# A decoder layer on one core: zeros multiplied in TensorE's waits, table clearing on ScalarE's queue, four dispatches between weightings

## The chip, the core and the metric

One core of one Trainium2 chip runs the whole program. Its engines are TensorE (PE in the rows, its weight loads PEld), VectorE (DVE), ScalarE (ACT), GpSimd (POOL) and SyncE (SP); each runs its own instructions in order and they meet through semaphores. SPq and ACTq mark DMA issues on SyncE and ScalarE. The metric is the time of one execution on the device in microseconds, lower is better; several executions are given with their median.

## The reference, cut to what matters

A decoder layer with three parts, each ended by a residual sum and a layer norm, for 4 batches of 512 tokens of 256 channels:

```
x = layernorm(x + linear_attention(x))       # 16 heads of 16, gated q and k, elu + 1, normalizer
x = layernorm(x + window_attention(x, ctx))  # 16 heads; each token sees 3 rows of its context, with rope
x = layernorm(x + mixture(x))                # 64 experts, 8 per token, chosen in 4 of 8 groups, plus a shared one
```

In the mixture every token goes through eight of 64 small gated networks (256 to 176 to 256), weighted by the gate's scores, and all go through the shared one.

## The kernel before, in words

The attention part works on four batches in a pipeline that is written out by hand. `body(c, a, b)` emits one pass for each engine: `inputs` are the steps that project batch c, `first` those of the first attention and its norm for batch a, `second` those of the window attention, its norm, the gate and the shared network for batch b. `batches` calls it as `body(0, None, None)`, `body(1, 0, None)` (the setup pass: it also multiplies weights together in `products_qk`, `products_vo` and `products_sum`), a loop of two passes `body(b + 2, b + 1, b)`, then `body(None, 3, 2)` and `body(None, None, 3)`, which is `alone`. The order of the calls in `body` is the order of an engine's instructions, and each call waits on counting semaphores for the steps that it needs. PSUM's eight banks are S0 to S3 and X0 to X3.

In a pass the window attention of batch b goes like this. TensorE makes queries (L658), VectorE the scores from them (L1314), then the maximum (lg, L1335), ScalarE the exponential (ex, L1056), VectorE the attention weights `at` (L1342). POOL and VectorE each weigh one of two rows per tile (`weigh`, L1786 and L1349) into p2 and p1, VectorE adds them into cl (`latents`, L1357), TensorE transposes cl (L679) and multiplies by wo (L688). Behind its four weightings POOL has `keys` (kcs) and `residual` (xb) of batch a; VectorE needs xb for `project` (x1p, L1288). On ScalarE, `project_in` copies out the gate (L1005) and the values; VectorE's `gated` (L1260) waits for that gate, and TensorE's `context` for the values.

The gate's choice gives each token eight slots in a table in DRAM, `expert_rows`, of 64 experts; `dispatch` on POOL writes a batch there with 32 indirect DMAs (L1795), one for each tile of 128 tokens and choice, at the end of the pass. The row blocks of the experts are padded: the first 128 rows of each expert's region are rows that point to a spare row, written once from `pad`, a tile of 128 x 321 in SBUF (10.3 MB in DRAM), and two of the three copies of the result table `acc` are cleared once from `zero` (2 MB each). SyncE issues these three DMAs, behind the loads of ctxT and of x for batch 1 (0.5 MB each) and ahead of its loop, in which the next load of xT is the first step.

When all batches are done, the expert part loads blocks of 128 rows (xg, L475 on SyncE), transposes them (L893), multiplies (L900, L913, L920) and adds the results into `acc` with indirect DMAs (L1845).

Of the kernel before, what the change touches and what calls it, by code (L numbers as in the profile page):

```python
# [36 lines left out]
P = 128  # L37
# [33 lines left out]
def decoder_layer(nc, a_in):  # L71
    ctx = ExitStack()
    with ctx:
# [276 lines left out]
        def _(sp):  # L350
# [73 lines left out]
            def sums(b):  # L424

                for t in range(NT):
# [8 lines left out]
            sp.dma_start(rows.rearrange("(e r) c -> r e c", e=E)[0:P],  # L435
                         pad[:].unsqueeze(1).broadcast_to([P, E, XW])).then_inc(st_pad, 16)
            for i in range(1, NACC):
                sp.dma_start(acc[i][0:B * S, :].rearrange("(t p) c -> p t c", p=P),
                             zero[:, 0:C].unsqueeze(1).broadcast_to([P, B * NT, C])).then_inc(st_pad, 16)
# [71 lines left out]
        def _(pe):  # L511
            mm, tr = nc.tensor.matmul, nc.tensor.transpose

# [252 lines left out]
            def alone(b):  # L766

                queries(b, 2, first_in_X=2)
                ranks_read(b)
                for t in tiles(FIRST):  # L770
                    latents(b, t, alone_in)
                queries(b, 3, range(0, 2), 2)
                values(b, 0, alone_in)
                queries(b, 3, range(2, H2 // HG), 2)
                values(b, 1, alone_in)
                transpose_x2(b, FIRST, alone_in)
                logits(b, FIRST, alone_in)
                scored(b, 4)
                shared_up(b, 0)
                latents(b, 2, alone_in)  # L780
                logits_read(b, FIRST)
                values(b, 2, alone_in, range(0, 5))
                ranks(b, FIRST, X2)
                values(b, 2, alone_in, range(5, H2 // 2))
                latents(b, 3, alone_in)
                latents_read(b)
                values(b, 3, alone_in)
                ranks_read(b, FIRST)
                shared_hidden(b, 0)
                transpose_x2(b, REST, alone_in)  # L790
                logits(b, REST, alone_in)
                shared_up(b, 1)
                shared_down(b, 0, FIRST)
                ranks(b, REST)
                logits_read(b, REST)
                counts(b)
                shared_hidden(b, 1)
                block_sums(b)
                shared_up(b, 2)
                shared_down(b, 1)  # L800
                shared_hidden(b, 2)
                shared_up(b, 3)
                shared_down(b, 2)
                shared_hidden(b, 3)
                shared_down(b, 3)

            def body(c, a, b):
# [20 lines left out]
                if setup:  # L828
                    products_qk()
                second(latents, 0)  # L830
# [13 lines left out]
                second(values, 2)  # L844
                first(transpose_x1)
# [3 lines left out]
                if setup:  # L849
                    products_vo(1)  # L850
# [28 lines left out]
            pe.wait_ge(sm["dv_end"], CREDIT + 2)  # L879
            pe.wait_ge(sm["dv_acc"], B * NT + CREDIT)  # L880
# [61 lines left out]
            place = places(slots)  # L942
            transpose_rows((0, 1), 0, False)
# [21 lines left out]
        def _(act):  # L965
# [143 lines left out]
            def body(c, a, b):  # L1109
# [43 lines left out]
                if setup:  # L1153
                    products_sum()
                second(shared_down, 3)

# [520 lines left out]
        def _(po):  # L1677
# [111 lines left out]
            def dispatch(b, ts=ALL, choices=range(TOPK)):  # L1789
                po.wait_ge(sm["dv_stg"], n(b, NT, ts.stop))  # L1790
                po.wait_ge(sm["dv_slot"], n(b, NT, ts.stop))
                hold()
# [18 lines left out]
            def body(c, a, b):  # L1811
# [5 lines left out]
                for t in range(NT):  # L1817
                    second(weigh, t)
                first(keys)
# [10 lines left out]
                second(dispatch, ALL if c is not None else FIRST)  # L1830
# [4 lines left out]
            batches(po, body)  # L1835
# [103 lines left out]
```

## Time and profile before

| | |
|---|---|
| three runs | 974.85, 972.27, 970.64 us; median 972.27 |
| the profiled execution | 978.03 us, its span 976.2 us |
| busy, share of the span | TensorE 84%, weight loads 59%, VectorE 53%, ScalarE 30%, POOL 55% |
| mean granted clock of TensorE | 0.919 |
| DMA | 149.38 MB, mean 153 GB/s |

A granted clock of 1.00 is 2.4 GHz and 0.50 is 1.2 GHz. The busy shares are means over stages with different limits, so the rows further on are taken from single stretches of the span. Up to about 505 us the attention part runs, then the experts until about 940.

### The profile page before, as it was taken

How to read it: one execution, taken by the hardware profiler on the slowest of the kernel's cores; microseconds unless marked ns; L12 is line 12 of the kernel's file. 1: busy time of each engine (PE TensorE's matmuls, PEld its weight loads, DVE VectorE, ACT ScalarE, POOL GpSimd, SP SyncE). 2: the span in 40 equal slices, each digit the busy share in tenths (PEclk: the TensorE clock that was granted, in tenths of full speed). 3: DMA queues.
4: the chain of work that ended last, by engine and by line, in shares of the span. 5: the costliest groups of instructions: out<-in, count | busy, mean ns of one | idle time of the engine just before them, and what ended most of it. 6: DMA issues, size and time to landing. Idle time of an engine off the chain costs nothing.

```text
span 976.2 us, 16912 instructions
## 1 busy us (share of the span) xinstructions
PE 819.1 (84%) x3643; PEld 573.9 (59%) x3644; DVE 519.8 (53%) x2625; ACT 296.3 (30%) x763; POOL 535.8 (55%) x512
## 2 busy tenths in 40 slices
PE   5869789897989498577659999999999998999940
PEld 2544456555755475355437777777677775777730
DVE  2255775797579848965713343343334342434326
ACT  2332132213321211011124444444344442444413
POOL 1430086377737763853735666666466654565644
PEclk9979898998999699877779999999899998999985
DMA  8659712240313126720346789988789897688767
GB/s 240 159 158 270 243 33 76 75 159 34 101 45 140 54 66 248 244 95 27 131 128 110 139 187 214 222 195 201 178 181 209 179 196 174 131 181 172 119 155 251
DMA packets 109648, 149.38 MB, mean 153 GB/s; under 512 B 14304, under 2 KB 89033, under 8 KB 109417
## 3 DMA queue, kind: packets, MB, share of 16 engines
q1 hardware_dynamic: 78025, 102.36, 36.3%
q0 software_dynamic: 31008, 46.09, 24.4%
q10 hardware_dynamic: 576, 0.52, 0.2%
q8 instruction: 11, 0.18, 0.1%
q14 instruction: 28, 0.23, 0.1%
HBM read 83.94 MB, written 64.99 MB: 153 GB/s over the span
## 4 chain that ended last, share of the span: by engine, by line
PE 50%; DVE 17%; issue 14%; POOL 8%; DMA 5%; SPq 4%; ACT 1%; ACTq 0%; DVEq 0%; POOLq 0%
PE bank L900 16%; PE bank L920 13%; POOL expert_rows L1795 5%; PE bank L688 4%; DVE p L1314 3%; DMA xg<-expert_rows 3%; PE bank L893 3%; PE bank L913 3%; PE bank L570 3%; PE bank L679 2%; DVE cl L1357 1%; PE bank L629 1%; DVE g L1390 1%; DMA fc<-acc 1%; PE bank L705 1%
## 5 line engine op out<-in xcount | busy, mean ns | idle before, releaser
L1845 POOL DMA_INDIRECT acc<-ye,tw x164 | 255.8, 1560 | 184.6 <-ACT ye L1176 119.5
L900 PE MATMUL bank<-wgu,xgT 128*128 x672 | 216.4, 466 | 0.0
L1795 POOL DMA_INDIRECT expert_rows<-stg,slot x128 | 125.7, 982 | 96.6 <-DVE slot L1434 57.9
L920 PE MATMUL bank<-wd,hT 88*128 x656 | 158.5, 385 | 0.0
L900 PEld LDWEIGHTS bank<-wgu,xgT 128*128 128x128 f32 x672 | 123.3, 194 | 55.1 <-issue 3.0
L920 PEld LDWEIGHTS bank<-wd,hT 88*128 88x128 f32 x656 | 120.0, 193 | 13.7
L1625 DVE TENSOR_TENSOR hh<-sg,bank 128x176 f32<-128x176 f32 x166 | 56.0, 337 | 131.0 <-ACT sg L1169 131.0
L1630 DVE COPY hT<-bank 88x256 f32<-88x256 f32 x166 | 62.6, 415 | 106.1 <-PE bank L913 106.0
L1314 DVE CUSTOM_DVE_ANT_0 p<-bank,dj 128x128 f32<-128x128 f32 x496 | 106.4, 285 | 10.4 <-PE bank L658 10.3
L1169 ACT ACTIVATE sg<-bank 128x176 f32<-128x176 f32 x166 | 52.6, 317 | 170.5 <-PE bank L900 170.5
L1176 ACT ACTIVATE ye<-bank,tw 128x256 f32<-128x256 f32 x164 | 77.4, 473 | 72.2 <-PE bank L920 37.2
L570 PE MATMUL bank<-wcat,xT 128*128 128x512 f32 x128 | 63.9, 635 | 12.4 <-ACT wkc L975 6.4
L1786 POOL TENSOR_TENSOR p<-at,dj 128x1024 f32<-128x1024 f32 x16 | 36.1, 2269 | 65.7 <-DVE at L1342 58.2
L893 PE MATMUL bank<-ident,xg 128*128 128x128 f32 x336 | 53.4, 278 | 18.2 <-DMA xg<-expert_rows 18.0
L893 PEld LDWEIGHTS bank<-ident,xg 128*128 128x128 f32 x336 | 41.7, 142 | 43.7 <-DMA xg<-expert_rows 23.2
L688 PE MATMUL bank<-wo,cT 128*128 128x256 f32 x256 | 60.6, 391 | 2.7 <-issue 1.4
L1164 ACT ACTIVATE xgT<-bank 128x256 f32<-128x256 f32 x168 | 56.1, 381 | 17.2 <-PE bank L893 17.1
L658 PE MATMUL bank<-mabs,qcT 96*128 96x512 f32 x112 | 54.9, 616 | 5.1 <-DVE ac L1446 2.8
L688 PEld LDWEIGHTS bank<-wo,cT 128*128 128x128 f32 x256 | 49.1, 197 | 11.0 <-issue 3.0
L679 PE MATMUL bank<-ident,cl 128*128 128x128 f32 x128 | 22.9, 338 | 35.8 <-DVE cl L1357 34.3
L913 PE MATMUL bank<-ident,hh 128*88 128x128 f32 x332 | 51.1, 275 | 0.1
L570 PEld LDWEIGHTS bank<-wcat,xT 128*128 128x128 f32 x128 | 24.5, 206 | 41.9 <-issue 39.4
(247 smaller groups left out, 1076.1 us busy)
## 6 DMA issues: line engine op xcount, KB each, us to landing
xg<-expert_rows SPq DMA_DIRECT2D x170, 160.5 KB, 2.4
wgu<-in_wgu SPq DMA_DIRECT2D x48, 352.0 KB
expert_rows<-pad SPq DMA_DIRECT2D x1, 10272.0 KB, 44.5
wd<-in_wd SPq DMA_DIRECT2D x48, 176.0 KB
wgu<-in_wgu SPq DMA_DIRECT2D x1, 5632.0 KB
acc<-zero SPq DMA_DIRECT2D x2, 2048.0 KB, 34.6
key_table<-kcs SPq DMA_DIRECT2D x12, 256.0 KB
wd<-in_wd SPq DMA_DIRECT2D x1, 2816.0 KB
```

The costliest lines, as they stand in the source:

```text
L570: last = mm(bk[:, :], xT[:, k, t * P:(t + 1) * P], wcat[:, k, w0:w0 + 2 * C], start=(k == 0), stop=(bk is ab and k == KC - 1))
L688: mm(use[3][:, 0:C], cT[t % 2][:, i, :], wo2[:, i, :], start=(i == 0), stop=False)
L893: last = tr(bank[2 + u % 2][:, k * P:(k + 1) * P], xg[u][:, k * P:(k + 1) * P], ident[:])
L900: last = mm(bank[u % 2][:, 0:2 * I_R], xgT[u][:, k, :], wgu[:, place[u], k, :].rearrange("p o i -> p (o i)"), start=(k == 0), stop=(k == K ...
L913: last = tr(bank[4 + u % 2][0:IH, i * P:(i + 1) * P], hh[u % 2][:, i * IH:(i + 1) * IH], ident[:])
L920: last = mm(bank[6 + u % 2][:, 0:C], hT[u % 2][:, i, :], wd[:, place[u], i, :].rearrange("p o c -> p (o c)"), start=(i == 0), stop=(i == 1))
L1164: f(xgT[u][:], bank[2 + u % 2][:, 0:C].rearrange("p (k t) -> p k t", k=KC), ACT.Copy).then_inc(me["ac_xT"][u], 1)
L1176: f(ye[u][:], bank[6 + u % 2][:, 0:C], ACT.Copy, scale=tw[u][:, 1:2]).then_inc(me["ac_y"][u], 1)
L1314: last = v.tensor_tensor_reduce(out=out[:, g % 2, 2 * h + j, :], in0=(use or (X0, X1, X2, X3)[g])[:, h * KD:(h + 1) * KD], in1=dj[:, t, j, :],
L1630: v.tensor_copy(hT[u % 2][:], bank[4 + u % 2][0:IH, 0:2 * P].rearrange("p (i t) -> p i t", i=2)).then_inc(me["dv_hT"][u], 1)
L1795: g.indirect_dma_start(rows, bass.IndirectOffsetOnAxis(ap=slot[:, t, i:i + 1], axis=0), stg[:, t, :], None).then_inc(disp if t < NT // 2 e ...
L1845: g.indirect_dma_start(acc_all, bass.IndirectOffsetOnAxis(ap=tw[u][:, 0:1].bitcast(I32), axis=0), ye[u][:], None, compute_op=ALU.add).then ...
```

## The change

Five edits. (1) A helper `keep_warm` multiplies the identity by a tile of zeros into a bank that is free then; it is called in the passes (8 products, or 16 where c is None), five times in `alone` (15, 7, 6, 4, 4), in the setup pass (8), and twice ahead of the experts (8, 7). One call in `alone` has a wait ahead of it. (2) In the setup pass the second half of `products_vo` stands ahead of `transpose_x1`. (3) The padding rows and the zeros are issued by ScalarE, at the end of the setup pass, behind `products_sum`. (4) The last four of the 32 dispatches of a batch stand between and behind the four weightings of the next batch, in the passes of batches 1 and 2. (5) POOL's passes are written out for that instead of going through `batches`.

```
-            sp.dma_start(rows.rearrange("(e r) c -> r e c", e=E)[0:P],
-                         pad[:].unsqueeze(1).broadcast_to([P, E, XW])).then_inc(st_pad, 16)
-            for i in range(1, NACC):
-                sp.dma_start(acc[i][0:B * S, :].rearrange("(t p) c -> p t c", p=P),
-                             zero[:, 0:C].unsqueeze(1).broadcast_to([P, B * NT, C])).then_inc(st_pad, 16)
...
+            def keep_warm(bk, times):
+
+                for _ in range(times):
+                    mm(bk[:, 0:C], ident[:], zero[:, 0:C], start=True, stop=True)
...
                 ranks_read(b)
+                keep_warm(S3, 15)
                 for t in tiles(FIRST):
                     latents(b, t, alone_in)
...
+                pe.wait_ge(sm["dv_x2p"], n(b, NT, 2))
+                keep_warm(S3, 7)
                 transpose_x2(b, FIRST, alone_in)
                 logits(b, FIRST, alone_in)
                 scored(b, 4)
                 shared_up(b, 0)
+                keep_warm(X3, 6)
                 latents(b, 2, alone_in)
...
+                keep_warm(X3, 4)
                 transpose_x2(b, REST, alone_in)
...
+                keep_warm(S1, 4)
                 counts(b)
...
+                if b is not None:
+                    keep_warm(S3, 8 if c is not None else 16)
                 second(latents, 0)
...
+                if setup:
+                    products_vo(1)
+                    keep_warm(S0, 8)
                 first(transpose_x1)
                 second(latents_read)
                 second(transpose_x2, FIRST)
                 second(values, 3)
-                if setup:
-                    products_vo(1)
...
             pe.wait_ge(sm["dv_end"], CREDIT + 2)
+            keep_warm(S3, 8)
             pe.wait_ge(sm["dv_acc"], B * NT + CREDIT)
...
             place = places(slots)
+            keep_warm(S3, 7)
             transpose_rows((0, 1), 0, False)
...
                 if setup:
                     products_sum()
+                    clear_dram()
                 second(shared_down, 3)
+
+            def clear_dram():
+
+                act.wait_ge(sm["po_set"], 1 + CREDIT)
+                nc.scalar.dma_start(rows.rearrange("(e r) c -> r e c", e=E)[0:P],
+                                    pad[:].unsqueeze(1).broadcast_to([P, E, XW])).then_inc(st_pad, 16)
+                for i in range(1, NACC):
+                    nc.scalar.dma_start(acc[i][0:B * S, :].rearrange("(t p) c -> p t c", p=P),
+                                        zero[:, 0:C].unsqueeze(1).broadcast_to([P, B * NT, C])).then_inc(st_pad, 16)
...
+            HELD_BACK = range(TOPK - NT, TOPK)
...
                 for t in range(NT):
                     second(weigh, t)
+                    if b is not None and follows:
+                        dispatch(b - 1, slice(NT - 1, NT), HELD_BACK[t:t + 1], t == 0)
...
-                second(dispatch, ALL if c is not None else FIRST)
+                if c is not None:
+                    second(dispatch, slice(0, NT - 1))
+                    second(dispatch, slice(NT - 1, NT), range(0, TOPK - NT))
+                else:
+                    second(dispatch, FIRST)
...
-            batches(po, body)
+            body(0, None, None)
+            body(1, 0, None)
+            body(2, 1, 0, False)
+            with po.Fori(0, B - 3) as b:
+                body(b + 3, b + 2, b + 1)
+            body(None, B - 1, B - 2)
+            body(None, None, B - 1)
```

On TensorE, in the setup pass, these stand behind each other from the first attention's projection (wp) to the query latents (wqd) and the inputs' projection (wcat); wvuT and wout are the factors of `products_vo`. Before:

```order
L629 MATMUL bank<-wp,oT 128x256 x8
L636 MATMUL bank<-ident,x1p 128x128 x8
L533 MATMUL bank<-wout,wvuT 64x256 x8
L642 MATMUL bank<-x1T,wqd 96x512 x2
L570 MATMUL bank<-wcat,xT 128x512 x2
```

Now:

```order
L629 MATMUL bank<-wp,oT 128x256 x8
L533 MATMUL bank<-wout,wvuT 64x256 x8
L512 MATMUL bank<-zero,ident 128x256 x8
L636 MATMUL bank<-ident,x1p 128x128 x8
L642 MATMUL bank<-x1T,wqd 96x512 x2
L570 MATMUL bank<-wcat,xT 128x512 x2
```

The eight products have moved ahead of the transposes of x1p, and eight products of zeros stand behind them.

On ScalarE, the end of the setup pass and the start of the loop (the two rows L327 are the loop's head; gate and vs behind them belong to the last tile of batch 1). Before:

```order
L1010 ACTIVATE eqk<-qk 128x512
L1012 ACTIVATE eqk<-eqk,ln 128x512
L992 ACTIVATE wsum<-bank 64x256
L327 UNCONDITIONAL_BRANCH
L327 ISA
L1005 ACTIVATE gate<-bank 128x256
L1006 ACTIVATE vs<-bank 128x2x128
```

Now:

```order
L1021 ACTIVATE eqk<-qk 128x512
L1023 ACTIVATE eqk<-eqk,ln 128x512
L1003 ACTIVATE wsum<-bank 64x256
L1172 DMA expert_rows<-pad 128x64x321
L1175 DMA acc<-zero 128x16x256 x2
L327 UNCONDITIONAL_BRANCH
L327 ISA
L1016 ACTIVATE gate<-bank 128x256
L1017 ACTIVATE vs<-bank 128x2x128
```

The three DMA issues stand between the copy of wsum and the next gate.

On POOL, from the end of a pass in the loop to the keys of the next (dj is the last step before the dispatches, p the weighting, rtmp the first step of the keys). Before:

```order
L1767 TENSOR_TENSOR dj<-rtmp 128x8x32
L1795 DMA expert_rows<-stg,slot 139264x321 x32
L327 REGISTER_ALU
L327 COMPARE_AND_BRANCH
L1813 ISA
L1786 TENSOR_TENSOR p<-at,dj 128x1024 x4
L1713 TENSOR_TENSOR rtmp<-kraw,cos 128x4x32
```

Now:

```order
L1817 DMA expert_rows<-stg,slot 139264x321 x28
L1869 REGISTER_ALU
L1869 COMPARE_AND_BRANCH
L1838 ISA
L1807 TENSOR_TENSOR p<-at,dj 128x1024
L1817 DMA expert_rows<-stg,slot 139264x321
L1807 TENSOR_TENSOR p<-at,dj 128x1024
L1817 DMA expert_rows<-stg,slot 139264x321
L1807 TENSOR_TENSOR p<-at,dj 128x1024
L1817 DMA expert_rows<-stg,slot 139264x321
L1807 TENSOR_TENSOR p<-at,dj 128x1024
L1817 DMA expert_rows<-stg,slot 139264x321
```

Four of the 32 dispatches have moved behind the weightings of the next pass, one behind each.

## Rows read from the trace of the kernel before

**Rows 1.** Chain of work that ended last: start us, us, what.

```profile
68.38 54.31 issue
```

**Rows 2.** Windows: stretch, length, busy time of each engine, PEclk, DMA share, GB/s.

```profile
64.20:76.00 11.80, 9.60 (x29) 4.88 (x30) 4.35 (x9) 2.33 (x5) 4.11 (x6) 0.50 1.09 283
450.00:455.00 5.00, 4.56 (x13) 3.47 (x14) 1.72 (x8) 0.34 (x2) 0.00 (x0) 0.50 0.00 0
505.00:510.00 5.00, 4.63 (x10) 2.77 (x11) 0.89 (x5) 1.08 (x3) 0.00 (x0) 0.50 0.52 149
```

**Rows 3.** Timeline of SyncE's queue: start us, us, instruction, count.

```profile
59.70 0.51 SPq L435 DMA_DIRECT2D expert_rows<-pad  x1
60.25 43.79 SPq L438 DMA_DIRECT2D acc<-zero  x2
104.51 4.76 SPq L360 DMA_DIRECT2D xT<-in_xT  x1
```

**Rows 4.** Timeline of ScalarE; in brackets the idle time before and its releaser.

```profile
69.86 1.09 ACT L987 ACTIVATE wo<-bank 128x512 f32<-128x512 f32 x2 [12.57 <-PE bank L533]
...
89.39 0.38 ACT L1005 ACTIVATE gate<-bank 128x256 f32<-128x256 f32 x1 [5.62 <-PE bank L574]
...
488.37 0.34 ACTq L1107 DMA_DIRECT2D acc<-ac  x1
488.81 0.38 ACT L1083 ACTIVATE shT<-bank 128x256 f32<-128x256 f32 x1 [1.91 <-PE bank L723]
```

**Rows 5.** Timeline of VectorE, batch 0's gate product, maximum and attention weights.

```profile
91.96 0.68 DVE L1260 SCALAR_TENSOR_TENSOR qk<-gate,bank 128x512 f32<-128x512 f32 x1
...
115.38 0.36 DVE L1335 TENSOR_TENSOR lg<-lg,mx 128x192 f32<-128x192 f32 x1
...
121.30 0.37 DVE L1340 TENSOR_REDUCE den<-ex 128x64 f32<-128x192 f32 x1 [5.10 <-ACT ex L1056]
...
122.36 0.29 DVE L1342 TENSOR_TENSOR at<-ex,den 128x128 f32<-128x128 f32 x1
```

**Rows 6.** Timeline of TensorE, setup pass and the first pass behind it.

```profile
64.23 1.97 PE L636 MATMUL bank<-ident,x1p 128*128 128x128 f32 x8 [6.82 <-DVE x1p L1300]
...
71.97 3.73 PE L642 MATMUL bank<-x1T,wqd 128*96 128x512 f32 x4 [2.17 <-ACT x1T L1041]
...
83.82 3.70 PE L658 MATMUL bank<-mabs,qcT 96*128 96x512 f32 x8 [0.47 <-ACT wsum L992]
...
116.35 3.75 PE L570 MATMUL bank<-wcat,xT 128*128 128x512 f32 x4 [5.01 <-DMA xT<-in_xT]
```

**Rows 7.** Timeline of POOL, dispatches and weightings.

```profile
222.63 1.00 POOL L1795 DMA_INDIRECT expert_rows<-stg,slot  x1 [0.30 <-issue]
225.84 4.79 POOL L1786 TENSOR_TENSOR p<-at,dj 128x1024 f32<-128x1024 f32 x2 [2.21 <-DVE at L1342]
231.86 2.75 POOL L1786 TENSOR_TENSOR p<-at,dj 128x1024 f32<-128x1024 f32 x1 [1.23 <-DVE cl L1357]
...
411.99 1.80 POOL L1795 DMA_INDIRECT expert_rows<-stg,slot  x1 [0.16 <-issue]
```

**Rows 8.** Timeline of VectorE, the sum with the residual in the pass of batch 1.

```profile
244.70 0.76 DVE L1288 TENSOR_TENSOR x1p<-bank,xb 128x256 f32<-128x256 f32 x2 [2.61 <-POOL xb L1743]
```

**Rows 9.** Timeline of TensorE, the pass of batch 2, alone and the first expert rows.

```profile
333.67 1.94 PE L679 MATMUL bank<-ident,cl 128*128 128x128 f32 x8 [12.39 <-DVE cl L1357]
...
413.06 1.94 PE L679 MATMUL bank<-ident,cl 128*128 128x128 f32 x8 [8.56 <-DVE cl L1357]
...
418.58 3.26 PE L658 MATMUL bank<-mabs,qcT 96*128 96x512 f32 x4
...
450.44 4.60 PE L688 MATMUL bank<-wo,cT 128*128 128x256 f32 x10 [1.37 <-issue]
...
505.06 0.69 PE L893 MATMUL bank<-ident,xg 128*128 128x128 f32 x2 [9.51 <-DMA xg<-expert_rows]
```

**Rows 10.** Timeline of POOL, the last batch's first dispatch.

```profile
457.34 1.01 POOL L1795 DMA_INDIRECT expert_rows<-stg,slot  x1 [13.35 <-DVE slot L1434]
```

More of the change, by code:

```diff
@@ L1787, in weigh, with dispatch @@
                                 dj[:, t, 1, 0:LAT].unsqueeze(1).broadcast_to([P, H2, LAT]), ALU.mult).then_inc(sm["po_p2"], 1)
[L1789 to L1792, printed above, removed]
+            def dispatch(b, ts=ALL, choices=range(TOPK), waits=True):
+                if waits:
+                    po.wait_ge(sm["dv_stg"], n(b, NT, ts.stop))
+                    po.wait_ge(sm["dv_slot"], n(b, NT, ts.stop))
+                    hold()
                 for t in tiles(ts):
@@ L1809, in alone, with body @@
                 dispatch(b, REST)
-            def body(c, a, b):
+            HELD_BACK = range(TOPK - NT, TOPK)
+            def body(c, a, b, follows=True):
                 _, first, second = parts(c, a, b)
```

## The prediction

> **What bounds the kernel now.** I read the chain of waits first, then the queue of DMA issues, then each engine's timeline around the edits. The chain has one hole: from 68.38 it names nothing for 54.31 us [rows 1], which is the first pass of the attention part. There VectorE works through the scores of batch 0, and from its first gate product at 91.96 to the end of the maximum at 115.38 + 0.36 = 115.74 it hardly pauses [rows 5]. Then it waits 5.10 us for ScalarE's exponential [rows 5], because ScalarE first copies out an input product of TensorE, and that one waited 5.01 us for xT [rows 6]. 
>
> In later batches POOL, VectorE and TensorE wait for each other in turn, and the last batch before the experts ends on a run of dispatches that starts on POOL at 457.34 after a wait of 13.35 us for a slot [rows 10]. The granted clock is 0.50, which is 1.2 GHz, in stretches behind TensorE's waits [rows 2]; a product there is costed at twice its time at 2.4 GHz.
>
> **The change part by part.** *Products moved and eight zeros ahead of transpose_x1.* TensorE waits 6.82 us there [rows 6]. A product of 256 columns is two records, and ten records took 4.60 us at 0.50 [rows 2, 9], so one product costs 0.92 us at 1.2 GHz and 0.46 at 2.4. The eight moved products (1.85 us by the halved time) and the eight zeros (3.7) are 5.6 us and fit in the wait. Three things follow. The transposes, 1.97 us at 0.50 [rows 2, 6], take 1.0. ScalarE's two copies of wo, which stood ahead of x1T's copies at 69.86 with 1.09 us [rows 4], are done earlier, so that query_latents starts at 64.23 + 1.0 + 1.1 (copies of x1T) = 66.4 instead of 71.97. And it takes 1.9 us instead of 3.73 [rows 6]. That is 5.6 + 1.8 = 7.4 us: the first scores' queries, which began 0.47 us behind the copy of wsum at 83.82 [rows 6], begin at 76.4.
>
> *Padding rows and zeros on ScalarE.* The three issues stand behind that copy of wsum, at 76.4. Nothing in the trace shows ScalarE with a large copy, but its small ones stand in its stream: an issue of 0.34 us at 488.37 is followed at 488.81 by the next ACTIVATE [rows 4]. So the question is only how long the issues hold. On SyncE they took 60.25 + 43.79 - 59.70 = 44.3 us [rows 3], which is the upper bound; the lower is 40, since two loads of 0.5 MB went out just ahead on the same engines (1 MB beside 14.5 MB that took some 55 us, about 4 us). A value near zero is the second rival. I take 42, since xT's 0.5 MB now competes. Until 76.4 + 42 = 118.4 ScalarE does nothing. What is queued behind it is the gate of the input product that it had been idle 5.62 us for and took at 89.39 [rows 4]; VectorE's gate product of 91.96 waits for that, and the scores of three tiles stand behind it in VectorE's order; TensorE's next step, the key products, waits for ScalarE too. So the gate product starts at 118.4 + 0.1 + 0.4 = 118.9, or 26.9 us late. The wait for xT is gone, since SyncE is free and the load has all that time: 5.1 us back [rows 5]. From the gate product to the end of the attention weights are 115.74 - 91.96 = 23.8 us, 0.1 and 1.75 (122.65 less 120.90, the exponential's start 0.4 ahead of the row at 121.30), which gives 144.5 against 122.65 [rows 5]: **+21.8 us**. The break-even is a hold of 20 us.
>
> The Trainium skill speaks against this edit: Perfetto Trace Analysis, section "DMA Instruction — HWDGE (DVE, Sync)", has the sequencer locked while descriptors are made and free for its next instruction only afterwards. SyncE's rows agree in that a second issue took 34.5 us and a third 9.3; they differ for the first, which let go after 0.51 us. By the page's rule alone the hold would be longer by what is left of the third.
>
> *Four dispatches between weightings* (two passes: the batches at about 226 and 328). POOL had finished its dispatches at 223.63 and then idled 2.21 us before the first weighting [rows 7], so ending 5 us earlier gains nothing there. Between weightings a dispatch costs from 1.30 us (0.30 + 1.00 in a run) to 2.10 (1.80 alone behind a weighting, and the 0.30) [rows 7]; I take 1.6, between them, as three of the four are lone ones behind a weighting but also let VectorE's sums run undisturbed. Two waits of 1.23 us for VectorE hide a part (one row shows it [rows 7], the other repeats it): 4 x 1.6 - 2.46 = 3.9 us. Behind the fourth stand the keys and the residual, and VectorE already waited 2.61 us for that residual at 244.70 [rows 8], so the delay passes on. **+8 us** for two passes, between 5.5 and 12 by the two ends; nothing if later waits take it.
>
> *Zeros in the passes* (8, 8 and 16): the wait of 12.39 us at 333.67 [rows 9] takes 16 x 0.46 = 7.4 us at 2.4 GHz but not 14.7 at 1.2. They can gain some 2 us (half of two transposes of 1.94) or lose about as much; since POOL is late there by the term before, **0**.
>
> *Zeros in alone.* The wait of 8.56 us before 413.06 [rows 9] takes 15 x 0.46 = 6.9 us. Behind it two blocks of eight transposes (1.94 each, as long as the eight at 64.23 took at 0.50 [rows 2, 6]) and then four query records (3.26) [rows 9] ran slow; at 2.4 GHz they save 1.0, 1.0 and, with the clock back before their end, 1.2, together 3.2 us, all ahead of the slot that POOL waits for. The zeros further on can save half of 1.94 and of 4.60 [rows 9], 3.3 more, if the clock holds over the rest of that wait. From 3.2 to 6.5: **-5 us**, nearer the full value as later zeros shorten the second half too.
>
> *Zeros before the experts.* TensorE waited 9.51 us and then ran 505 to 510 at 0.50 [rows 2, 9], busy 4.63 us. Fifteen zeros in two groups fit (6.9 us), and half of 4.63 is **-2.3 us**.
>
> Sum: 21.8 + 8 + 0 - 5 - 2.3 = 22.5. The profiled execution took 978.03 with a span of 976.2, which makes it 1000.5; that execution lies 5.8 above the median, and on the median the same step is 972.27 + 22.5 = **994.8 us**.
>
> **Rivals.** (1) ScalarE held, dispatches hidden: later waits in the pass take up POOL's delay. For it: SyncE and TensorE have waits there; against it: VectorE's wait for the residual [rows 8]. 978.03 + 14.5, on the median 986.8.
>
> (2) The other side: ScalarE is not held, because its queue takes the three issues in some half a microsecond each as SyncE's first one did [rows 3]. Then the 7.4 us of the setup and the 5.1 us of xT are both gained, and 8 - 5 - 2.3 come as above: -11.8, on the median 960.5 (955 to 967). Against it speaks that the issues behind the first one were held on SyncE by the same copies, 44.3 us in all [rows 3], so I give it little. It decides where the hold is under 20 us. The Trainium skill's DMA: Bandwidth & Descriptors, section "Issuing engines are not separate DMA queues", says that issuing from several engines saves the sequencer's time for the issue, usually small beside the transfer. By that ScalarE would lose next to nothing and this rival's time would come; SyncE's rows do not agree.
>
> (3) A part of the hold: if ScalarE is let go once the padding rows' own descriptors are made and the zeros follow faster, the hold is some 25 to 35 us. Each us less is a us back: 978 to 988 on the median.
>
> **How the numbers follow.** ScalarE held about 40 us or more: 0.80, of which rival 1 has 0.15; rival 3: 0.07; rival 2: 0.13. The likeliest is 994.8, with its own range 983 to 1006 (a hold of 40 to 44, dispatches 5.5 to 12 or hidden, the zeros' gains 4 to 9). The range of 970 to 1006 adds rival 3 and leaves out rival 2 and the ends. A change of 0.5% is 4.9 us, about what three runs from 970.64 to 974.85 can tell from none. Rival 2 is faster, the low end of rival 3 is within, all else is slower: 0.13, 0.03, 0.84.
>
> **What would show it.** ScalarE's timeline would have two issues of zeros with some 35 and 9 us behind one of 0.5, and its gate copy at about 119; VectorE idle from about 85 until then; the attention weights of batch 0 at about 144; no wait for xT at TensorE; the residual on POOL some 4 us later against the first weighting in the two later passes; a granted clock of 1.00 after TensorE's waits at the places named. If ScalarE's issues of zeros take 1 us or less, the sign is wrong.

## The result and the profile after

The changed kernel takes 998.01 us (median of four runs, 992.69 to 1002.65) against 971.45 for the kernel before on the same chip (969.14 to 974.85): ratio 1.0255, 95% interval 1.0219 to 1.0292, slower by about 25 us. The forecast was 994.8, with 0.84 on slower. In what follows "zeros" are the products that TensorE makes to stay busy, "issues of zeros" and "copies" the DMAs that clear `acc`, and a hold is the time for which such an issue keeps the engine that makes it. The two profiled executions, 978.03 and 999.51, are 21.5 apart. Line numbers below are those of each kernel itself.

From the page of the changed kernel: busy time of the engines and the shares of the chain that ended last; then the span with the mean granted clock.

```profile
PE 851.9 (85%) x3825; PEld 602.1 (60%) x3826; DVE 514.6 (52%) x2625; ACT 296.8 (30%) x763; POOL 537.3 (54%) x512
...
PE 47%; DVE 16%; POOL 12%; issue 10%; DMA 6%; ACTq 4%; SPq 3%; ACT 1%; DVEq 0%; POOLq 0%
```

```profile
core 0: 997.7 us, clock 0.936
```

TensorE's mean clock rose from 0.919 to 0.936 and the kernel became slower. ScalarE's queue now holds 4% of the chain. The chain in order of time shows where, in the place of the hole of [rows 1]:

```profile
76.73 28.01 ACTq L1175
104.77 8.18 ACTq L1175
```

ScalarE's timeline around the moved issues, to set beside SyncE's in [rows 3]:

```profile
76.23 0.38 ACT L1003 ACTIVATE wsum<-bank 64x256 f32<-64x256 f32 x1 [1.33 <-PE bank L541]
76.24 0.45 ACTq L1172 DMA_DIRECT2D expert_rows<-pad  x1
76.73 36.22 ACTq L1175 DMA_DIRECT2D acc<-zero  x2
113.16 0.38 ACT L1016 ACTIVATE gate<-bank 128x256 f32<-128x256 f32 x1 [36.55 <-issue]
```

The padding rows let ScalarE go after 0.45 us; the first issue of zeros behind them held it 28.01 us and the second 8.18. The gate copy, which before came at 89.39 [rows 4], stands at 113.16. VectorE waits for it, and its batch 0 weights come 16.74 us later than at 122.36 [rows 5]:

```profile
113.77 0.69 DVE L1281 SCALAR_TENSOR_TENSOR qk<-gate,bank 128x512 f32<-128x512 f32 x1 [28.88 <-ACT gate L1016]
...
139.10 0.29 DVE L1363 TENSOR_TENSOR at<-ex,den 128x128 f32<-128x128 f32 x1
```

SyncE, free now, issues xT at 84.15 instead of 104.51, and TensorE's input product no longer waits for it. In the setup pass TensorE's timeline has, where [rows 6] had 64.23 and 71.97:

```profile
58.68 3.72 PE L512 MATMUL bank<-zero,ident 128*128 128x256 f32 x16
63.71 1.10 PE L636 MATMUL bank<-ident,x1p 128*128 128x128 f32 x8 [1.30 <-DVE x1p L1321]
65.54 3.51 PE L642 MATMUL bank<-x1T,wqd 128*96 128x512 f32 x4 [0.74 <-ACT x1T L1052]
```

POOL in the pass of batch 1, where [rows 7] had weightings alone, and VectorE's wait for the residual, 2.61 us in [rows 8]:

```profile
243.75 2.93 POOL L1807 TENSOR_TENSOR p<-at,dj 128x1024 f32<-128x1024 f32 x1 [7.41 <-DVE at L1363]
246.84 2.04 POOL L1817 DMA_INDIRECT expert_rows<-stg,slot  x1 [0.16 <-issue]
248.92 1.99 POOL L1807 TENSOR_TENSOR p<-at,dj 128x1024 f32<-128x1024 f32 x1
...
259.31 0.99 POOL L1817 DMA_INDIRECT expert_rows<-stg,slot  x1 [0.16 <-issue]
...
262.92 2.34 POOL L1764 TENSOR_TENSOR xb<-xb,bp 128x1024 f32<-128x1024 f32 x1
```

```profile
265.36 0.76 DVE L1309 TENSOR_TENSOR x1p<-bank,xb 128x256 f32<-128x256 f32 x2 [7.32 <-POOL xb L1764]
```

POOL's idle time ahead of the weightings grew from 2.21 to 7.41 us, so what was taken from the end of the pass bought nothing; the residual comes 19.17 us behind the first weighting, 16.42 before (225.84 to 242.26). In the last batch and ahead of the experts, TensorE's timeline and two windows show the zeros and what ran behind them (compare [rows 9] and the third row of [rows 2]; the third number from a window's end is the granted clock):

```profile
427.40 6.64 PE L512 MATMUL bank<-zero,ident 128*128 128x256 f32 x30
436.02 1.09 PE L679 MATMUL bank<-ident,cl 128*128 128x128 f32 x8 [1.98 <-DVE cl L1378]
...
438.63 1.94 PE L679 MATMUL bank<-ident,cl 128*128 128x128 f32 x8 [1.42 <-ACT kv0T L1074]
...
440.58 3.62 PE L658 MATMUL bank<-mabs,qcT 96*128 96x512 f32 x4
...
463.20 2.75 PE L512 MATMUL bank<-zero,ident 128*128 128x256 f32 x12
469.30 1.97 PE L679 MATMUL bank<-ident,cl 128*128 128x128 f32 x8 [3.35 <-DVE cl L1378]
...
517.09 6.64 PE L512 MATMUL bank<-zero,ident 128*128 128x256 f32 x30
527.21 0.69 PE L903 MATMUL bank<-ident,xg 128*128 128x128 f32 x2 [3.49 <-DMA xg<-expert_rows]
```

```profile
437.00:440.00 3.00, 1.58 (x9) 1.40 (x8) 2.96 (x28) 1.24 (x3) 2.25 (x3) 0.56 0.33 122
...
527.00:530.00 3.00, 2.61 (x7) 1.70 (x8) 0.55 (x4) 0.77 (x2) 0.00 (x0) 0.50 0.50 144
```

The zeros ran at full clock (15 of them in 6.64 us) and ended 1.98, 3.35 and 3.49 us before the wait did. One block of eight transposes became fast (1.09 us for 1.94); the other transposes and the products by wo took as long as without zeros and the queries longer (3.62 us for 3.26), at a granted clock of 0.50. The 0.56 of the first window is that with some 0.4 us at 1.00 ahead of it, when the fast block ended. The last batch's first late dispatch, at 457.34 in [rows 10], stands at 479.75.

### The profile page after: what moved, and what is told of

It is laid out like the page before. It is cut to its first block, busy times and chain, and to the rows that moved or that the text cites. A ratio compares the mean times of both kernels' runs of the same rounds, so it can differ in the third digit from the quotient of the medians.

```text
span 997.7 us, 17258 instructions
## 1 busy us (share of the span) xinstructions
PE 851.9 (85%) x3825; PEld 602.1 (60%) x3826; DVE 514.6 (52%) x2625; ACT 296.8 (30%) x763; POOL 537.3 (54%) x512
## 4 chain that ended last, share of the span: by engine, by line
PE 47%; DVE 16%; POOL 12%; issue 10%; DMA 6%; ACTq 4%; SPq 3%; ACT 1%; DVEq 0%; POOLq 0%
PE bank L910 16%; PE bank L930 12%; POOL expert_rows L1817 7%; ACTq L1175 4%; PE bank L688 3%; PE bank L903 3%; DVE p L1335 3%; PE bank L923 3%; DMA xg<-expert_rows 3%; PE bank L570 3%; POOL p L1807 2%; DMA acc<-ye,tw 2%; PE bank L705 1%; DMA fc<-acc 1%; PE bank L679 1%
## 5 line engine op out<-in xcount | busy, mean ns | idle before, releaser
L1817 POOL DMA_INDIRECT expert_rows<-stg,slot x128 | 131.8, 1029 | 96.7 <-DVE slot L1455 59.2
L1197 ACT ACTIVATE ye<-bank,tw 128x256 f32<-128x256 f32 x164 | 77.7, 474 | 70.9 <-PE bank L930 36.7
L570 PE MATMUL bank<-wcat,xT 128*128 128x512 f32 x128 | 60.5, 608 | 7.5 <-ACT wkc L986 6.5
L688 PE MATMUL bank<-wo,cT 128*128 128x256 f32 x256 | 62.7, 400 | 4.0 <-issue 1.4
L512 PE MATMUL bank<-zero,ident 128*128 128x256 f32 x182 | 44.8, 404 | 5.6 <-DVE sc L1335 3.0
L923 PEld LDWEIGHTS bank<-ident,hh 128*88 128x88 f32 x332 | 39.2, 124 | 10.6 <-issue 0.5
```

Source lines behind the costliest of these rows:

```text
L570: last = mm(bk[:, :], xT[:, k, t * P:(t + 1) * P], wcat[:, k, w0:w0 + 2 * C], start=(k == 0), stop=(bk is ab and k == KC - 1))
L688: mm(use[3][:, 0:C], cT[t % 2][:, i, :], wo2[:, i, :], start=(i == 0), stop=False)
L923: last = tr(bank[4 + u % 2][0:IH, i * P:(i + 1) * P], hh[u % 2][:, i * IH:(i + 1) * IH], ident[:])
L1197: f(ye[u][:], bank[6 + u % 2][:, 0:C], ACT.Copy, scale=tw[u][:, 1:2]).then_inc(me["ac_y"][u], 1)
L1817: g.indirect_dma_start(rows, bass.IndirectOffsetOnAxis(ap=slot[:, t, i:i + 1], axis=0), stg[:, t, :], None).then_inc(disp if t < NT // 2 e ...
```

## The experiments

Each ratio is to runs of the kernel before on the same chip, with its 95% interval. The last four columns cut the span of each profiled execution in stretches: to POOL's first weighting of batch 0 (a), from there to the first dispatch of batch 2 (b), from there to the first expert rows on TensorE (c), and the rest (d).

```
run                   ratio    interval           a       b       c       d
before                1                           122.73  264.62  117.71  471.14
the change            1.0255   1.0219 to 1.0292   139.47  270.94  116.80  470.49
a_sync                1.0042   1.0010 to 1.0074   125.00  270.63  117.14  468.13
a_no_hold_back        1.0214   1.0194 to 1.0234   148.26  268.47  114.61  466.76
a_no_zeros            1.0267   1.0241 to 1.0293   143.91  270.96  117.87  467.36
a_late_sync           0.9903   0.9880 to 0.9927   110.15  271.33  117.46  467.36
b_act                 1.0291   1.0235 to 1.0347   151.76  263.80  117.64  474.80
b_hold_back           1.0057   1.0031 to 1.0083   124.82  273.41  117.58  471.79
best                  0.9835   0.9774 to 0.9896   110.14  261.53  116.98  470.25
best_long             0.9782   0.9718 to 0.9845   111.02  262.37  110.82  467.89
a_pad_last            0.9966   0.9942 to 0.9989   111.91  271.19  117.24  467.76
long_split            0.9802   0.9771 to 0.9833   111.11  265.37  110.65  466.87
long_no_setup_zeros   0.9868   0.9836 to 0.9900   112.53  265.19  111.06  465.72
long_pass_zeros       0.9889   0.9853 to 0.9925   110.33  267.88  111.58  470.41
```

Stretch d holds no edit, only the first expert steps that zeros ahead of them can speed by 2 us, yet it goes from 465.7 to 474.8: a single span tells little under 9 us there, while b and c repeat within some 4 us among kernels with the same edits, and so does a, except where ScalarE is held (139.47 to 148.26 among the three kernels with the change's issues and setup pass).

**a_sync: the issues back on SyncE, all else as changed.** SyncE's three issues stand ahead of its loop again, and the call of `clear_dram` is gone:

```
-                    clear_dram()
...
+            sp.dma_start(rows.rearrange("(e r) c -> r e c", e=E)[0:P],
+                         pad[:].unsqueeze(1).broadcast_to([P, E, XW])).then_inc(st_pad, 16)
...
             with sp.Fori(0, B - 2) as b:
```

> The changed kernel with the three issues of padding rows and zeros back on SyncE, at their old place; all other edits stay. Theory 1 (ScalarE's hold of 36.7 us is the loss, and SyncE's hold costs only the late xT): ScalarE's gate copy of the setup pass comes at about 83 instead of 113, xT lands at about 109 as before the change, so the 7.4 us that the setup pass is ahead end in a longer wait for xT; attention weights of batch 0 at about 122, the dispatches between weightings still cost 5.3 us, the zeros give 1.4: about 982 in the profile, 975 median, ratio 1.004 to the kernel before. Rival A (the 7.4 us of the setup pass count whoever issues the copies): about 968. Rival B (the place of the issues is not what costs): 990 or more.

The ratio is 1.0042, as theory 1 had it. That one edit takes back about 2% of the 2.5. The 7.4 us of the setup pass are swallowed as expected; TensorE's wait for xT grew from 5.01 us to:

```profile
118.62 3.75 PE L575 MATMUL bank<-wcat,xT 128*128 128x512 f32 x4 [14.72 <-DMA xT<-in_xT]
```

**a_no_hold_back: the dispatches as before, all else as changed.**

```
                 for t in range(NT):
                     second(weigh, t)
-                    if b is not None and follows:
-                        dispatch(b - 1, slice(NT - 1, NT), HELD_BACK[t:t + 1], t == 0)
...
+                second(dispatch, ALL if c is not None else FIRST)
```

> The changed kernel with all 32 dispatches of a batch at the end of its pass again; all other edits stay. Theory 1 (the dispatches between weightings lie on the path): 5.3 us less than the changed kernel, by the drift of the first dispatch against the attention weights in the two traces (+2.4 and +2.9), so about 993, ratio 1.022; VectorE's wait for the residual falls back to some 2.6 us. Rival A (as forecast, 4 us for each of two passes): 990. Rival B (later waits hide them): no difference, 998.

The ratio is 1.0214, about 4 us under the changed kernel and near theory 1, but the intervals overlap, so the ratio alone doesn't settle it. In the trace the residual stands 16.40 us behind the first weighting again. Stretch b is only 2.5 us shorter; that the zeros of the passes, which stay here, cost something of their own once the dispatches are gone is argued from long_pass_zeros, below.

**a_no_zeros: no zeros in the passes, the last batch and ahead of the experts.**

```
-                    keep_warm(S3, 8 if c is not None else 16)
...
-                keep_warm(S3, 15)
...
-            keep_warm(S3, 7)
             transpose_rows((0, 1), 0, False)
```

> The changed kernel without the zeros in the passes, in the last batch and ahead of the experts; those of the setup pass stay. Theory 1 (the zeros end before the wait does and the clock falls in what is left, so they give only some 1.4 us): about 999.5, ratio 1.029, with granted clocks of 0.50 behind the same waits as with zeros. Rival A (as forecast: 5 in the last batch and 2.3 ahead of the experts): 1005, ratio 1.035. Rival B (the zeros delay what stands behind them): 996 or less.

The ratio is 1.0267 against 1.0255, no difference beyond the intervals. Rival A's 1.035, the 7.3 us of the forecast, is ruled out; theory 1's 1.4 us can't be told from nothing. Stretch c is 1.1 us longer, b the same.

**a_late_sync: the issues on SyncE, one step later.**

```
+            next_x(2)
             sp.dma_start(rows.rearrange("(e r) c -> r e c", e=E)[0:P],
...
+            keys(1)
+            next_rest(2)
+            sums(0)
-            with sp.Fori(0, B - 2) as b:
+            with sp.Fori(1, B - 2) as b:
```

> The changed kernel with the three issues on SyncE, but one step later: behind the load of xT for batch 2 and ahead of the key table of batch 1 (the first turn of SyncE's loop is written out for that). Theory 1 (a hold costs only what stands behind it on the issuing engine): neither ScalarE nor the load of xT is held; attention weights of batch 0 at about 110 (122.65 less 7.4 and 5.1), SyncE free again at about 127, when the key table of batch 1 is due; 978 - 12.5 + 5.3 - 1.4 = 969 in the profile, 963 median, ratio 0.991. Rival A (the key table is late by the hold): 968 or more, with the gather on POOL waiting. Rival B (the bytes of the copies slow the pass wherever they are issued): 975 or more.

The ratio is 0.9903, as theory 1 had it: the same bytes, issued where the engine has nothing to do, turn 2.5% slower into 1% faster. SyncE's queue there:

```profile
83.64 0.33 SPq L360 DMA_DIRECT2D xT<-in_xT  x1
84.01 0.43 SPq L436 DMA_DIRECT2D expert_rows<-pad  x1
84.49 43.88 SPq L439 DMA_DIRECT2D acc<-zero  x2
128.56 8.64 SPq L402 DMA_DIRECT2D key_table<-kcs  x3
```

The hold is there in full (43.88 us); nothing waits for SyncE until the key table, which itself is held 8.64 us and costs POOL's gather a wait of 3.42.

**b_act: the kernel before, with the issues alone moved to ScalarE.** The edit is the `clear_dram` of the change.

> The kernel before with one edit alone: the three issues of padding rows and zeros move from SyncE to the end of ScalarE's setup pass. Theory 1 (ScalarE is held, and everything in the pass waits for its gate copy): the issues start behind the copy of wsum at about 83.5 instead of 76.2, so with a hold of 37 to 42 us the gate comes at 120 to 126, VectorE's gate product is 29 to 34 us late, 5.1 of it given back by the early xT: ratio 1.025 to 1.030. Rival A (the setup pass's 7.4 us do not pass through to the hold's end): ratio 1.018. Rival B (the hold on ScalarE alone is not what costs): 1.005 or less.

The ratio is 1.0291, within theory 1. ScalarE's rows:

```profile
84.57 40.66 ACTq L1159 DMA_DIRECT2D acc<-zero  x2
125.44 0.38 ACT L1000 ACTIVATE gate<-bank 128x256 f32<-128x256 f32 x1 [40.99 <-issue]
```

**b_hold_back: the kernel before, with the four dispatches between weightings alone.** The edit is POOL's part of the change.

> The kernel before with one edit alone: four dispatches of a batch between the next batch's weightings. Theory 1 (2.2 to 2.8 us for each of two passes pass on through the residual): 5 us, ratio 1.005; in the trace the residual stands some 19 us behind the first weighting instead of 16.4. Rival A (as forecast): 8 us, ratio 1.008. Rival B (taken by later waits): ratio 1.000 to 1.002.

The ratio is 1.0057, which is 5.6 us (3.0 to 8.1), so they are not hidden; theory 1's 5 us and rival A's 8 both lie in the interval. Stretch b is 8.8 us longer; over all runs it is 270.6 to 273.4 with the dispatches between weightings and 261.5 to 265.4 without them and without zeros in the passes, which makes some 7.5 us. In the two passes the residual stands 19.18 and 19.17 us behind the first weighting; before, 16.42.

**a_pad_last: the order of the three issues on ScalarE turned round, all else as changed.**

```
-                nc.scalar.dma_start(rows.rearrange("(e r) c -> r e c", e=E)[0:P],
-                                    pad[:].unsqueeze(1).broadcast_to([P, E, XW])).then_inc(st_pad, 16)
                 for i in range(1, NACC):
                     nc.scalar.dma_start(acc[i][0:B * S, :].rearrange("(t p) c -> p t c", p=P),
                                         zero[:, 0:C].unsqueeze(1).broadcast_to([P, B * NT, C])).then_inc(st_pad, 16)
+                nc.scalar.dma_start(rows.rearrange("(e r) c -> r e c", e=E)[0:P],
+                                    pad[:].unsqueeze(1).broadcast_to([P, E, XW])).then_inc(st_pad, 16)
```

> The changed kernel with the three issues on ScalarE in another order: the two of zeros (2 MB each) first, the padding rows (10.3 MB) last; all other edits stay. Theory 1 (an issue is held until the copy ahead of it on the same engine is handed over, and the last one is let go at once): 0.5 us, then twice 7 to 9 us (34.5 us for the 10.3 MB on SyncE before is 3.35 us for each MB; the 9.3 us there stood behind 2 MB), so ScalarE is free at 91 to 95 instead of 113: ratio 0.997 to 1.004. Rival A (what holds is the sum of the bytes): a hold of 37 to 41 us as now, ratio 1.0255.

The ratio is 0.9966: faster than the kernel before, by an exchange of lines, and rival A is refuted. What holds is what is queued ahead on the same engine, and the largest copy at the end has nothing behind it. The hold is shorter than theory 1 had it, 8.5 us for 14 to 18, so an issue doesn't wait for all of the copy ahead (the last section has the count):

```profile
76.72 2.61 ACTq L1173 DMA_DIRECT2D acc<-zero  x2
79.36 6.03 ACTq L1175 DMA_DIRECT2D expert_rows<-pad  x1
85.59 0.38 ACT L1016 ACTIVATE gate<-bank 128x256 f32<-128x256 f32 x1 [8.50 <-issue]
```

**best and best_long: a_late_sync without the dispatches between weightings and without zeros in the passes; best_long has more zeros.**

```
-                keep_warm(S3, 15)
+                keep_warm(S3, 19)
...
-                keep_warm(X3, 6)
+                keep_warm(X3, 13)
...
-            keep_warm(S3, 7)
+            keep_warm(S3, 14)
             transpose_rows((0, 1), 0, False)
```

> The changed kernel with the three issues on SyncE behind the load of xT for batch 2, all 32 dispatches at the end of a pass, no zeros in the passes; kept are the products moved ahead and the zeros of the setup pass, of the last batch and ahead of the experts. Theory 1 (12.5 us from the setup pass and xT, some 1 us from the other zeros): 964.5 in a profile of 978, ratio 0.986. Rival A (the clock falls in the last pass as it did without the dispatches between weightings): some 3 us more, ratio 0.990. Rival B (what the dispatches cost alone is hidden here): as with them, 0.990.

> The kernel of the run named best with more zeros in three waits of TensorE: 19 in place of 15 in the first wait of the last batch, 13 in place of 6 in a later one, 14 in place of 7 ahead of the experts, so that they end within 0.3 us of the wait's end instead of 2.0, 3.4 and 3.5 us ahead of it. Theory 1 (the clock falls in what the zeros leave of a wait): the transposes and products behind these waits run at a granted 1.00; by the rows at 0.50, 2.3 us ahead of the experts and 3 to 5 us in the last batch, of which the last batch's part counts only where POOL waits for it: 4 to 7 us less than best. Rival A (the clock falls whatever stands in the wait): no difference. Rival B (the zeros now reach past the wait): 1 to 3 us more than best.

The ratios are 0.9835 and 0.9782. The first is nearest theory 1's 0.986, with the rivals' 0.990 just outside its interval; the second is 5.6 us lower, within theory 1's 4 to 7. The intervals overlap, so the traces decide. TensorE in best_long, where the zeros end 0.29, 0.33 and 0.65 us before the wait does:

```profile
390.38 8.37 PE L521 MATMUL bank<-zero,ident 128*128 128x256 f32 x38
399.03 1.09 PE L688 MATMUL bank<-ident,cl 128*128 128x128 f32 x8 [0.29 <-DVE cl L1384]
...
401.65 1.06 PE L688 MATMUL bank<-ident,cl 128*128 128x128 f32 x8 [1.42 <-ACT kv0T L1081]
...
402.66 1.88 PE L667 MATMUL bank<-mabs,qcT 96*128 96x512 f32 x4
...
429.60 1.09 PE L688 MATMUL bank<-ident,cl 128*128 128x128 f32 x8 [0.33 <-DVE cl L1384]
432.17 2.40 PE L697 MATMUL bank<-wo,cT 128*128 128x256 f32 x10 [1.37 <-issue]
...
484.21 0.44 PE L910 MATMUL bank<-ident,xg 128*128 128x128 f32 x2 [0.65 <-DMA xg<-expert_rows]
```

All of it is fast now: 1.94 became 1.06, 3.62 became 1.88, the products by wo 2.40 for 4.60. Stretch c groups by these zeros whatever else was changed: 117.6 to 117.9 without them (four traces), 116.8 to 117.5 with those of the change (five; 114.6 in a sixth, a_no_hold_back, where the transposes behind the later zeros took 1.11 us for 1.97), 110.7 to 111.6 with more (four). Zeros that end early give about 0.6 us, zeros that last until the wait ends about 6.7.

**long_split: best_long with the zeros' copies on SyncE at their old place and the padding rows alone on ScalarE.**

> The kernel of the run named best_long with the copies divided: the zeros on SyncE at their old place (59.7, ahead of its loop), the padding rows alone on ScalarE at the end of its setup pass. Theory 1 (one large issue with none behind it lets its engine go in half a microsecond): ScalarE's gate copy at about 82, SyncE free at about 70 and xT in time, and the key table of batch 1 not held (it took 8.7 us in best_long): 0 to 2.5 us less than best_long, ratio 0.975 to 0.978. Rival A (ScalarE is held by the padding rows themselves): 20 us or more above best_long. Rival B (the padding rows in flight make xT late): 3 to 8 us above best_long.

The ratio is 0.9802, as best_long within the intervals, so rival A is refuted; of rival B's late xT the trace has nothing (stretch a is 111.11 for 111.02). ScalarE's rows show theory 1: 10.3 MB handed over in 0.45 us, and the gate copy waits for TensorE, as before.

```profile
76.83 0.45 ACTq L1173 DMA_DIRECT2D expert_rows<-pad  x1
82.82 0.38 ACT L1017 ACTIVATE gate<-bank 128x256 f32<-128x256 f32 x1 [5.62 <-PE bank L577]
```

The key table was issued in 1.51 us instead of 8.72, but the first dispatch came no sooner (59.73 us behind the first weighting, 58.33 in best_long), so nothing was gained by it.

**long_no_setup_zeros and long_pass_zeros: best_long without the setup pass's zeros, and with the passes' zeros of the change.**

```
-                    keep_warm(S0, 8)
```

> The kernel of the run named best_long without the eight zeros of the setup pass; the products stay moved ahead. Theory 1 (the moved products give most of the setup pass's gain, the zeros the faster transposes, 1.1 us instead of 1.97): 1 to 2 us more than best_long, ratio 0.979 to 0.980. Rival A (the zeros give half of the 7.4 us or more): 4 us more, ratio 0.982. Rival B (nothing): 0.978.

```
+                if b is not None:
+                    keep_warm(S3, 8 if c is not None else 16)
```

> The kernel of the run named best_long with the zeros of the passes as in the changed kernel (8, 8 and 16). Theory 1 (they shorten transposes that POOL and VectorE do not wait for, and move where the clock falls later, as in the last pass without the dispatches between weightings, where the gate's products and the queries ran at 0.50): 2 to 4 us more than best_long, ratio 0.980 to 0.982. Rival A (as forecast): no difference within 1 us. Rival B (they gain what two blocks of transposes save): 2 us less.

They came out at 0.9868 and 0.9889, both above best_long's interval (the first one's own reaches into it), and some 6 and 9 us above long_split, which shared their chip and whose interval ends below both of theirs. The setup's zeros: stretch a is 1.4 us longer without them than in long_split (112.53 for 111.11), from transposes of 1.97 us instead of 1.09. That is theory 1's size; the ratio by itself is nearer rival A's 0.982, and the rest of it has no place in the trace and stays open. For the passes' zeros the sign is theory 1's and the ratio more than its 2 to 4 us; stretch b is 2.5 us longer than long_split's and 5.5 longer than best_long's, and d, where nothing was edited, 3.5 and 2.5. Windows of long_pass_zeros, then of best_long, at the wait with the zeros and at the gate's products and queries of the last pass:

```profile
312.00:316.00 4.00, 3.69 (x9) 3.01 (x10) 3.52 (x13) 1.42 (x2) 2.00 (x3) 0.50 0.34 123
356.00:360.00 4.00, 4.00 (x15) 3.19 (x15) 0.76 (x2) 0.38 (x1) 3.92 (x6) 0.50 0.00 0
360.00:364.00 4.00, 4.00 (x6) 1.69 (x5) 3.93 (x32) 0.00 (x0) 0.26 (x1) 0.50 0.64 207
```

```profile
312.00:316.00 4.00, 0.00 (x0) 0.00 (x0) 2.70 (x5) 1.31 (x2) 2.31 (x2) 0.50 0.11 41
355.00:359.00 4.00, 4.00 (x16) 2.35 (x16) 2.58 (x3) 0.38 (x1) 3.92 (x6) 1.00 0.02 6
```

In the wait the clock is at 0.50 in both, so the zeros there run slow (32 records took 9.58 us). In the last pass TensorE is at 0.50 in the first kernel and at 1.00 in the second, in the same work behind the same waits of 1.54 and 0.29 us. That isn't the zeros' doing alone: long_split has none there and ran its queries at 0.50 too (5.43 us for 2.79), so what sets this fall is not settled.

## Why the prediction held, step by step

The sign and its cause held; that the time came so near (994.8 for 998.01) was in part luck. Between the profiled executions the terms were, forecast and measured by the stretches:

```
                                                        forecast  measured
setup pass, ScalarE's hold, xT (stretch a)                +21.8    +16.7
dispatches between weightings, zeros in the passes (b)     +8       +6.3
zeros in the last batch and ahead of the experts (c, d)    -7.3     -1.6
```

The last term was mis-sized outright, by 5.7 us in these two spans. By the groups of stretch c above, zeros like these give some 0.6 us, and the first expert steps got no shorter. That a shorter hold in this execution (5.1) and the dispatches (1.7) covered the miss is luck.

**Setup pass.** The first scores' queries were forecast at 76.4 and began at 76.66. Inside, errors cancelled: the query latents started 0.9 us earlier than said and took 3.51 us, not 1.9, almost all of it at 0.50 again, and the input product behind them took 1.88 us for 2.43 before. The latents did run in 1.96 in six other traces, long_pass_zeros among them, so the same zeros ahead don't always keep the clock over that step. In a_late_sync, where nothing is held, stretch a is 12.6 us shorter than before, as the forecast's 7.4 and 5.1 together.

**ScalarE's hold.** The mechanism is shown: b_act costs it alone, a_sync and a_late_sync take it away, a_pad_last shrinks it by order alone, long_split removes it. The size was 36.7 us for 42 in the profiled execution, and the gate product at 113.77 for 118.9; in three other traces with the same issues the gate waited 40.99, 41.26 and 41.62, so 42 was near and this execution was a short one. Perfetto Trace Analysis of the Trainium skill, section "DMA Instruction — HWDGE (DVE, Sync)", has the sequencer locked while an instruction's descriptors are made and free for the next one only afterwards. The rows here do not agree: the copy of 10.3 MB locked ScalarE for 0.45 us, and the next issue, of 2 MB, for 28.01. DMA: Bandwidth & Descriptors of the Trainium skill, section "Issuing engines are not separate DMA queues", calls the sequencer's time for an issue usually small beside the transfer. Long_split's 0.45 us agrees, the 36.22 us here do not.

**The loads of xT.** As forecast, no wait; a_sync shows the other side, a wait of 14.72 us that takes the setup pass's gain.

**Dispatches.** Forecast 8 (5.5 to 12); 5.6 by b_hold_back's ratio and some 7.5 by stretch b. The mechanism is as said for the residual, 2.75 us late in each pass. The lone dispatches took up to 2.04 us and 0.16, and the third weighting got shorter than before (2.75 at 231.86 [rows 7]; 1.92 at 253.13). No step had the fall of the clock in the last pass (queries of 5.25 to 5.43 us for 2.79), which all six runs with these dispatches show; as four runs without them show it too, it isn't shown to be theirs, and against the two of those four without zeros in the passes (265.3) the dispatches cost 6.1.

**Zeros in the last batch and ahead of the experts.** This is the step that failed: "15 x 0.46 = 6.9 us" fit in the wait of 8.56, and the work behind was taken as fast. What the zeros leave of a wait was left out for the first one, and for the later ones stood only as "if the clock holds over the rest of that wait". They left 2.0 to 3.5 us, and behind those the clock was at 0.50 for all but one block. The forecast's price itself was near: with zeros until the wait's end the last batch and its end (c) gave 6.7 us and the first expert steps 2.2 (from the first to the next transposes of expert rows: 5.61 us before, 5.88 after, 3.39 in best_long).

**Zeros in the passes.** Forecast 0 and nothing with the dispatches between weightings (stretch b 270.94 with, 270.96 without); without those dispatches they cost some 4 us (268.47 and 267.88 against a mean of 263.8), or 2.9 against the two of these with the fall of the clock (265.3).

The rivals: rival 2 (ScalarE let go in half a microsecond an issue) is refuted for this order and true for a single issue; rival 1 (dispatches hidden) is refuted by b_hold_back; of rival 3's 25 to 35 us, no trace shows a hold.

## What to carry to other kernels

A large copy costs the engine that issues the next DMA behind it, so look at what that engine does next, put the largest copy last, or issue it where the engine has nothing to do: one order of three lines was worth 3% here, and a later place 3.5%. Zeros that ended 2.0 to 3.5 us before the wait did gave some 0.6 us here, zeros that lasted until its end some 6.7, so work that was to keep the clock up had to last until the real work started; it belongs only where the work behind it is on the path. Best_long, with both, is 2.2% faster than the kernel before.

## What the runs showed that was not expected

- Turning the order round shortened the hold more than the bytes say: 8.5 us for the same two copies of 2 MB that, behind the padding rows, took 8.18 for the second alone. The DMA packets on ScalarE's queue show the size of it: the padding rows are 8208 packets, each copy of zeros 2064. In the changed kernel the two issues of zeros let go when 6490 and 8570 packets had started, which leaves 1718 and 1702 of what stood ahead of them. With the order turned round, the second issue of zeros let go at 522 and the padding rows at 2565, which leaves 1542 and 1563. The three other traces with these issues on ScalarE leave 1644 to 1773. So a hold there lasted until all but some 1,500 to 1,800 packets of what was queued ahead had started, whichever copy they came from; why that many is not shown.
- On SyncE, with nothing ahead but loads, two issues of zeros took 4.82 us (long_split).
- The granted clock of the same queries of the last pass, behind the same waits of 1.54 and 0.29 us, was 1.00 in the kernel before, b_act, best and best_long (2.79 us) and 0.50 in the ten others (5.25 to 5.44): the wait just ahead of a stretch doesn't tell its clock by itself.
- An issue held by a copy also holds the small ones behind it: three key tables of 0.25 MB took 8.64 us behind the issues of zeros (a_late_sync) and 1.53 without those ahead (after the change).
